# Last edge stage: the products of row vectors and edge directions computed by ScalarE in 64-column copies instead of by VectorE

## The chip, the cores and the metric

The kernel runs on one core of one Trainium2 chip. The metric is device time in microseconds (us) from start to end of one execution; several executions are made and their median counts. In the code and in the profile VectorE is DVE, ScalarE is ACT, TensorE is PE (its weight loads are PEld), GpSimd is POOL, and SyncE, which only issues loads here, is SP. All data is float32.

## The reference, cut to what matters

Four graph layers run one after the other over 3125 nodes and 53125 edges. The change touches the edge part of the last one:

```python
up0 = h0 @ W_up0                                   # per node, 64 channels
up1 = jnp.einsum('ncx,cd->ndx', h1, W_up1)         # per node, 64 channels x 3 directions
r = silu(silu(silu(edge_rbf @ M1) @ M2) @ M3)      # per edge
tpw = (r @ M4).reshape(-1, 4, C)                   # C = 64
x0, x1 = up0[snd], up1[snd]
sh0, sh1 = edge_sh[:, 0], edge_sh[:, 1:]           # 1 and 3 numbers per edge
m0e = tpw[:, 0] * x0 * sh0[:, None] + tpw[:, 3] * jnp.einsum('ecx,ex->ec', x1, sh1) * inv3
m1e = tpw[:, 1][:, :, None] * x0[:, :, None] * sh1[:, None, :] + tpw[:, 2][:, :, None] * x1 * sh0[:, None, None]
msg0 = segment_sum(m0e, rcv);  msg1 = segment_sum(m1e, rcv)
```

The part in question is the inner product `einsum('ecx,ex->ec', x1, sh1)`: three products per channel and edge, and their sum.

## The kernel before, in words

The program is a row of stages with a barrier between them; `edge_messages` is the one before the last. It works in steps. A step is a group of `GE = 512` edges, 4 tiles (`J = 4`) of 128 edges, one edge per partition. There are 132 steps in 33 rounds of `NB = 4`: each engine has a loop over rounds, and in its body the four steps of a round are written out. `front(k, i, b)` is the first part of step k (buffer `b` of 4), and it is issued one step ahead of the rest, so 133 fronts run for 132 steps.

What each engine does, in its own fixed order:

- **SP** loads of step k the sender indices, the receiver keys, the directions `sh` (4 numbers per edge) and the transposed `rbf`, once the last product of step k-4 (`m1`) is done. **POOL** waits for these loads and gathers the senders' rows, 4 indirect DMAs of 128 rows x 256 numbers into `rows[b]`.
- **PE**, in `front(k)`: three small matrix products `z0`, `z1`, `z2` (each needs the Silu of the one before), then `tp` (L1494), 4 matmuls that give the weights `tpw` in PSUM. Between them stand the scatter sums of step k-2 (`sums_of`, L1475): tiles 0 and 1 after z0, tile 2 after z1, tile 3 after z2. They need `m1` of that step. The last step of a round has its sums behind everything else of the round, all four tiles together, and the first front of a round carries none.
- **ACT**, in `front(k)`: the three Silus r0, r1, r2 (L1513), each when its z is there, and then four copies of 256 columns (L1519) that multiply the gathered rows with direction 0 (`by_sh0`), one per tile, with the edge's number as a scale per partition. Ahead of the copies it waits for the gathers, the loads and for `m1` of step k-2, whose buffer they overwrite. r0 of a step waits for tp of the step before.
- **DVE**, per step, in this order. `front(k+1)`: the receivers relative to the window (`rel`), the one-hot matrices `hot` (4 instructions), then `by_sh` (L1543: one instruction, 768 columns, the rows' three vector parts times the directions 1 to 3), then two additions `dot2` and `dot` (L1544, L1545). `products(k)` (L1558 to L1566): seven instructions that make the messages out of `tp`, `by_sh0`, `dot`, the rows and `sh`; the last is `m1`. `merge(k-1)` (L1573): the sums of step k-1 are added to the node totals. The merge of a round's last step stands at the end of the round.

Progress is told by counting semaphores (`Stages`), one per engine and part: `act.wait_ge(pe_f.sem, pe_f.at("tp", k - 1))` waits for stage tp of step k-1. `link` issues an instruction on DVE and makes DVE wait for its end. Steps are numbered in a round as 4 to 7 below, the next round begins with 8.

Of the kernel before, what the change touches and what calls it, by code (L numbers as in the profile page):

```python
# [5 lines left out]
ALU = mybir.AluOpType  # L6
ACT = mybir.ActivationFunctionType
# [5 lines left out]
P = 128  # L13
# [9 lines left out]
J = 4  # L23
# [17 lines left out]
C3 = 64  # L41
# [62 lines left out]
def settle(eng):  # L104

    eng.nop(nofuse=True)
# [1284 lines left out]
def edge_messages(nc, m, o, table, total):  # L1391
# [4 lines left out]
    with ExitStack() as ctx:  # L1396
# [3 lines left out]
        sem = lambda n: ctx.enter_context(nc.semaphore(f"e3_{n}"))  # L1400
        many = lambda n, s, d=F32: [one(f"{n}{b}", s, d) for b in range(NB)]
        idx, dst_c = many("idx", [P, J], I32), many("dst_c", [P, J])
        sh, rbf = many("sh", [P, J, 4]), many("rbf", [2 * D_EA16, GE // 2])
        rows = many("rows", [P, J, D])
        rel, hot = many("rel", [P, J]), many("hot", [P, J, P])
        by_sh = two("by_sh", [P, J, 3, C3])
        dot = two("dot", [P, J, C3])
        by_sh0 = two("by_sh0", [P, J, 4, C3])
# [6 lines left out]
        tp = [bank(f"tp{b}", J * D) for b in range(2)]  # L1415
# [1 line left out]
        weights_in, zeroed = sem("weights"), sem("zeroed")  # L1417
        loaded = [sem(f"loaded{b}") for b in range(NB)]
        gathered = [m.dma_sem(f"e3_gathered{b}") for b in range(NB)]
        pe_f, act_f = Stages(sem("mlp"), ["z0", "z1", "z2", "tp"]), Stages(sem("act"), ["r0", "r1", "r2", "by_sh0"])  # L1420
        pe_b = Stages(sem("sums"), ["sum"])
        dve_f = Stages(sem("dve_front"), ["rel", "hot", "by_sh", "dot2", "dot"])
        dve_b = Stages(sem("dve_back"), ["tp0", "tp3", "m0", "x0_part", "tp2", "tp1", "m1"])
        merges = Stages(sem("merges"), ["merged"])
        block = ctx.enter_context(nc.Block())
# [78 lines left out]
        @block.scalar  # L1504
        def _(act):
            act.sem_inc(act_f.sem, act_f.start)

            def front(k, i, b):
                for l in range(3):
                    if l == 0:  # L1510
                        act.wait_ge(pe_f.sem, pe_f.at("tp", k - 1))
                    act.wait_ge(pe_f.sem, pe_f.at(f"z{l}", k))
                    nc.scalar.activation(r[l][:, :], z[l % 2][:, 0:GE // 2], ACT.Silu).then_inc(act_f.sem, 1)  # L1513
                act.wait_ge(gathered[b], 16 * J * (i + 1))
                act.wait_ge(loaded[b], 64 * (i + 1))
                act.wait_ge(dve_b.sem, dve_b.at("m1", k - 2))
                settle(act)
                for j in range(J):
                    ins = nc.scalar.activation(by_sh0[b % 2][:, j, :, :].rearrange("p t c -> p (t c)"), rows[b][:, j, :], ACT.Copy, scale=sh[b][:, j, 0:1])  # L1519
                ins.then_inc(act_f.sem, 1)  # L1520
            drive(act, o, front, None)

        @block.vector
        def _(dve):
            for s in (dve_f, dve_b, merges):
                dve.sem_inc(s.sem, s.start)
            dve.wait_ge(zeroed, 5)

            def front(k, i, b):
                def link(name, ins):  # L1530
                    ins.then_inc(dve_f.sem, 1)
                    dve.wait_ge(dve_f.sem, dve_f.at(name, k))

                w = window_of(dve, o, k)
                dve.wait_ge(loaded[b], 64 * (i + 1))
                link("rel", nc.vector.tensor_scalar(rel[b][:, :], dst_c[b][:, :], m.base[:, bass.ds(w, 1)], None, ALU.subtract))
                dve.wait_ge(pe_b.sem, pe_b.at("sum", k - NB))
                for j in range(J):
                    ins = nc.vector.tensor_scalar(hot[b][:, j, :], m.iota[:, :], rel[b][:, j:j + 1], None, ALU.is_equal)
                ins.then_inc(dve_f.sem, 1)  # L1540
                dve.wait_ge(gathered[b], 16 * J * (i + 1))
                x = rows[b][:, :, :].rearrange("p j (t c) -> p j t c", t=4)
                link("by_sh", nc.vector.tensor_tensor(by_sh[b % 2][:, :, :, :], x[:, :, 1:4, :], sh[b][:, :, 1:4].unsqueeze(3).broadcast_to([P, J, 3, C3]), ALU.mult))  # L1543
                link("dot2", nc.vector.tensor_tensor(dot[b % 2][:, :, :], by_sh[b % 2][:, :, 0, :], by_sh[b % 2][:, :, 1, :], ALU.add))  # L1544
                nc.vector.tensor_tensor(dot[b % 2][:, :, :], dot[b % 2][:, :, :], by_sh[b % 2][:, :, 2, :], ALU.add).then_inc(dve_f.sem, 1)  # L1545

            def products(k, i, b):
                def link(name, ins):
                    ins.then_inc(dve_b.sem, 1)
                    dve.wait_ge(dve_b.sem, dve_b.at(name, k))  # L1550

                x = rows[b][:, :, :].rearrange("p j (t c) -> p j t c", t=4)
                t = tp[b % 2][:, :].rearrange("p (j t c) -> p j t c", j=J, t=4)
                dve.wait_ge(dve_f.sem, dve_f.at("dot", k))
                dve.wait_ge(act_f.sem, act_f.at("by_sh0", k))
                dve.wait_ge(pe_f.sem, pe_f.at("tp", k))
                dve.wait_ge(pe_b.sem, pe_b.at("sum", k - NB))
                nc.vector.tensor_tensor(message[b][:, :, 0, :], t[:, :, 0, :], by_sh0[b % 2][:, :, 0, :], ALU.mult).then_inc(dve_b.sem, 1)  # L1558
                link("tp3", nc.vector.scalar_tensor_tensor(scalar_part[:, :, :], t[:, :, 3, :], float(3 ** -0.5), dot[b % 2][:, :, :], ALU.mult, ALU.mult))
                nc.vector.tensor_tensor(message[b][:, :, 0, :], message[b][:, :, 0, :], scalar_part[:, :, :], ALU.add).then_inc(dve_b.sem, 1)  # L1560
                link("x0_part", nc.vector.tensor_tensor(x0_part[:, :, :], t[:, :, 1, :], x[:, :, 0, :], ALU.mult))
                nc.vector.tensor_tensor(message[b][:, :, 1:4, :], by_sh0[b % 2][:, :, 1:4, :],
                                        t[:, :, 2:3, :].broadcast_to([P, J, 3, C3]), ALU.mult).then_inc(dve_b.sem, 1)
                link("tp1", nc.vector.tensor_tensor(vector_part[:, :, :, :], x0_part[:, :, :].unsqueeze(2).broadcast_to([P, J, 3, C3]),
                                                    sh[b][:, :, 1:4].unsqueeze(3).broadcast_to([P, J, 3, C3]), ALU.mult))
                nc.vector.tensor_tensor(message[b][:, :, 1:4, :], message[b][:, :, 1:4, :], vector_part[:, :, :, :], ALU.add).then_inc(dve_b.sem, 1)  # L1566

            def merge(k, i, b):
                w = window_of(dve, o, k)
                dve.wait_ge(pe_b.sem, pe_b.at("sum", k))  # L1570
                dve.wait_ge(merges.sem, merges.at("merged", k - 1))
                a = total[:, bass.ds(w, 1), :].rearrange("p a c -> p (a c)")
                nc.vector.tensor_tensor(a, a, sums[b % 2][:, 0:D], ALU.add).then_inc(merges.sem, 1)  # L1573
            drive_late(dve, o, front, products, merge)


# [362 lines left out]
```

## Time and profile before

| | us |
|---|---|
| median of 3 runs | 8996.68 (8986.79 to 9008.76) |
| the profiled execution's own time | 8963.5 |
| its span in the profile | 8961.5 |
| the edge stage in the span | about 7482 to 8640 |

| whole span | busy us | share |
|---|---|---|
| PE | 5269.6 | 59% |
| DVE | 5176.9 | 58% |
| POOL | 4014.8 | 45% |
| PEld | 3652.4 | 41% |
| ACT | 1700.5 | 19% |

The mean granted clock of TensorE over the span is 0.683 of full speed. A share over the whole span is a mean over stages with different limits; the edge stage is about an eighth of the time and has to be read by itself. In a row of the timeline the first two numbers are the start in us from the span's start and the length in us; several instructions of one kind in a row are merged (`x4`), and a bracket tells how long the engine had been idle before it and whose work ended the wait.

### The profile page before, as it was taken

How to read it: one execution, taken by the hardware profiler on the slowest of the kernel's cores; microseconds unless marked ns; L12 is line 12 of the kernel's file. 1: busy time of each engine (PE TensorE's matmuls, PEld its weight loads, DVE VectorE, ACT ScalarE, POOL GpSimd, SP SyncE). 2: the span in 40 equal slices, each digit the busy share in tenths (PEclk: the TensorE clock that was granted, in tenths of full speed). 3: DMA queues.
4: the chain of work that ended last, by engine and by line, in shares of the span. 5: the costliest groups of instructions: out<-in, count | busy, mean ns of one | idle time of the engine just before them, and what ended most of it. 6: DMA issues, size and time to landing. Idle time of an engine off the chain costs nothing. (4 is left out here: it accounts for less than half of the span.)

```text
span 8961.5 us, 95724 instructions
## 1 busy us (share of the span) xinstructions
PE 5269.6 (59%) x16529; PEld 3652.4 (41%) x16529; DVE 5176.9 (58%) x12302; ACT 1700.5 (19%) x4627; POOL 4014.8 (45%) x3802
## 2 busy tenths in 40 slices
PE   5775558355445555565666682553455545777764
PEld 4663338245412222244444372553333443444343
DVE  3332224666568888843666236664677725888854
ACT  0001110000045555532333100000000012333320
POOL 6771000455554444425666302666555534444420
PEclk8886665555578888876666655555666667888875
DMA  4441010244343333312333101433555512222210
GB/s 124 132 132 58 37 40 7 50 77 77 70 109 98 99 97 98 98 48 67 83 83 83 57 22 37 85 86 75 136 143 140 143 55 83 67 65 66 66 35 15
DMA packets 534327, 703.79 MB, mean 79 GB/s; under 512 B 303006, under 2 KB 345472, under 8 KB 534027
## 3 DMA queue, kind: packets, MB, share of 16 engines
q0 software_dynamic: 199632, 515.96, 20.9%
q1 hardware_dynamic: 303841, 186.54, 9.3%
q10 hardware_dynamic: 30816, 0.89, 0.2%
q14 instruction: 28, 0.23, 0.0%
q8 instruction: 10, 0.16, 0.0%
HBM read 649.14 MB, written 49.78 MB: 78 GB/s over the span
## 5 line engine op out<-in xcount | busy, mean ns | idle before, releaser
L801 PE MATMUL a_sums<-a_rows,ident 128*128 128x256 f32 (+1 forms) x3008 | 1460.3, 649 | 666.0 <-DVE a_rows L891 509.1
L788 POOL DMA_INDIRECT a_rows<-source,a_idx x1032 | 1205.6, 1168 | 990.3 <-DMA a_idx<-by_dst_slots 716.7
L801 PEld LDWEIGHTS a_sums<-a_rows,ident 128*128 128x128 f32 x3008 | 839.2, 287 | 1292.1 <-DVE a_rows L891 580.3
L859 DVE TENSOR_TENSOR a_mixed<-a_rows,own 128x1024 f32<-128x1024 f32 (+1 forms) x379 | 603.5, 1592 | 613.4 <-issue 233.2
L803 PE MATMUL a_sums<-a_old,ident 128*128 128x256 f32 (+1 forms) x752 | 456.5, 702 | 852.1 <-DVE a_old L897 554.1
L824 ACT ACTIVATE a_rows<-a_rows,a_score 128x128 f32<-128x128 f32 (+1 forms) x2580 | 865.1, 412 | 23.9
L1459 POOL DMA_INDIRECT e_rows<-table_up,e_idx x532 | 545.1, 1025 | 603.9 <-DMA e_rbf<-in_rbf_t 472.4
L788 POOL DMA_INDIRECT a_rows<-table_kv,a_idx x484 | 512.4, 1059 | 390.6 <-DMA a_idx<-by_row_slots 272.0
L803 PEld LDWEIGHTS a_sums<-a_old,ident 128*128 128x128 f32 x752 | 176.2, 269 | 1053.8 <-DVE a_old L897 660.4
L647 POOL DMA_INDIRECT by_dst_slots<-sd_pair,sd_place_i x440 | 450.9, 1025 | 327.2 <-issue 121.6
L356 POOL DMA_INDIRECT e_rows<-in_x,e_idx x532 | 503.7, 947 | 162.0 <-issue 151.4
L647 POOL DMA_INDIRECT by_row_slots<-sr_pair,sr_place_i x416 | 432.7, 1040 | 239.0 <-issue 116.0
L373 PE MATMUL e_sums<-e_rows,e_hot 128*128 128x256 f32 x1056 | 351.3, 492 | 220.6 <-DMA e_rows<-in_x,e_idx 186.5
L1475 PE MATMUL e_sums<-e_message,e_hot 128*128 128x256 f32 x1056 | 342.1, 442 | 183.5 <-DVE e_message L1566 183.5
L814 ACT ACT_TABLE_LOAD x2 | 2.6, 1283 | 2281.7 <-POOL a_top L781 2281.7
L673 PE MATMUL sd_at<-sd_run,sd_hot_t 128*128 128x26 f32 x880 | 209.7, 395 | 357.7 <-DVE sd_run L704 357.7
L673 PE MATMUL sr_at<-sr_run,sr_hot_t 128*128 128x26 f32 x832 | 198.2, 395 | 272.0 <-DVE sr_run L704 272.0
L373 PEld LDWEIGHTS e_sums<-e_rows,e_hot 128*128 128x128 f32 x1056 | 244.0, 242 | 276.9 <-DMA e_rows<-in_x,e_idx 93.4
L673 PEld LDWEIGHTS sd_at<-sd_run,sd_hot_t 128*128 128x128 f32 x880 | 196.0, 328 | 371.4 <-DVE sd_run L704 371.4
L831 ACT COPY total<-a_sums 128x256 f32 (+1 forms) x376 | 167.0, 444 | 914.9 <-PE a_sums L803 914.6
L1494 PE MATMUL e_tp<-e_m,e_r 128*128 128x512 f32 x532 | 318.4, 729 | 30.1 <-ACT e_r L1513 16.7
L1475 PEld LDWEIGHTS e_sums<-e_message,e_hot 128*128 128x128 f32 x1056 | 217.9, 217 | 281.9 <-DVE e_message L1566 247.8
(404 smaller groups left out, 10079.2 us busy)
## 6 DMA issues: line engine op xcount, KB each, us to landing
sd_row_r<-by_dst_key_in SPq DMA_DIRECT2D x110, 256.0 KB
sd_lo_r<-by_dst_key_in_lo SPq DMA_DIRECT2D x110, 256.0 KB
sr_row_r<-by_row_key_in SPq DMA_DIRECT2D x104, 256.0 KB
sr_lo_r<-by_row_key_in_lo SPq DMA_DIRECT2D x104, 256.0 KB
e_attr<-in_ea SPq DMA_DIRECT2D x133, 128.0 KB
a_rows<-source,a_idx POOLq DMA_INDIRECT x1032, 3.6
e_rows<-in_x,e_idx POOLq DMA_INDIRECT x532, 2.8
e_rows<-table_up,e_idx POOLq DMA_INDIRECT x532, 2.8
```

The lines of the kernel that those rows point to most:

```text
L356: pool.indirect_dma_start(out=rows[b][:, j, :], out_offset=None, in_=table, in_offset=bass.IndirectOffsetOnAxis(ap=idx[b][:, j:j + 1], axi ...
L373: mm = nc.tensor.matmul(sums[b][:, 0:W], hot[b][:, j, :], rows[b][:, j, 0:W], start=(j == 0), stop=(j == J - 1))
L647: pool.indirect_dma_start(out=o.slots, out_offset=bass.IndirectOffsetOnAxis(ap=place_i[b][:, j:j + 1], axis=0), in_=pair[b][:, j, 1:2], in ...
L673: mm = nc.tensor.matmul(at[b][:, j * WX:(j + 1) * WX], hot_t[b][:, j, :], run[b][:, j, :], start=True, stop=True)
L788: pool.indirect_dma_start(out=rows[b][:, j, :], out_offset=None, in_=table, in_offset=bass.IndirectOffsetOnAxis(ap=idx[b][:, j:j + 1], axi ...
L801: nc.tensor.matmul(sums[b % 2][:, 0:W], m.ident[:, :], rows[b][:, j, value:value + W], start=(j == 0), stop=False)
L803: nc.tensor.matmul(sums[b % 2][:, 0:W], m.ident[:, :], old[b % 2][:, :], start=False, stop=True).then_inc(sum_s.sem, 1)
L824: ins = nc.scalar.activation(span, span, ACT.Copy, scale=score[b][:, j, h:h + 1])
L859: link("mixed", nc.vector.tensor_tensor(mixed[:, :, :], rows[b][:, :, 0:W], here, ALU.max if att is not None else ALU.mult))
L1459: pool.indirect_dma_start(out=rows[b][:, j, :], out_offset=None, in_=table, in_offset=bass.IndirectOffsetOnAxis(ap=idx[b][:, j:j + 1], axi ...
L1475: mm = nc.tensor.matmul(sums[b % 2][:, 0:D], hot[b][:, j, :], message[b][:, j, :, :].rearrange("p t c -> p (t c)"), start=(j == 0), stop=( ...
L1494: mm = nc.tensor.matmul(tp[b % 2][:, c * 2 * D:(c + 1) * 2 * D], r[2][:, c * P:(c + 1) * P], weights[3][:, :], start=True, stop=True)
```

## The change

ACT now makes the three products with the directions 1 to 3 too: `scaled(j)` issues for tile j three copies of 64 columns (scale = the edge's direction 1, 2 or 3) and the copy of 256 columns with direction 0. `scaled(0)` and `scaled(1)` stand between r0 and r1, `scaled(2)` between r1 and r2, `scaled(3)` after r2. The waits for the gathers, the loads and `m1` of step k-2 move with them, to the place behind r0. On DVE the instruction `by_sh` is gone from `front(k+1)`, and the two additions move from `front(k+1)` into `products(k)`, ahead of its first product, behind a new wait for ACT's `by_sh` of step k.

```diff
-        pe_f, act_f = Stages(sem("mlp"), ["z0", "z1", "z2", "tp"]), Stages(sem("act"), ["r0", "r1", "r2", "by_sh0"])
+        pe_f, act_f = Stages(sem("mlp"), ["z0", "z1", "z2", "tp"]), Stages(sem("act"), ["r0", "r1", "r2", "by_sh"])
-        dve_f = Stages(sem("dve_front"), ["rel", "hot", "by_sh", "dot2", "dot"])
+        dve_f, dots_s = Stages(sem("dve_front"), ["rel", "hot"]), Stages(sem("dots"), ["dot2", "dot"])
...
             def front(k, i, b):
+                def scaled(j):
+                    for x in range(1, 4):
+                        nc.scalar.activation(by_sh[b % 2][:, j, x - 1, :], rows[b][:, j, x * C3:(x + 1) * C3], ACT.Copy, scale=sh[b][:, j, x:x + 1])
+                    return nc.scalar.activation(by_sh0[b % 2][:, j, :, :].rearrange("p t c -> p (t c)"), rows[b][:, j, :], ACT.Copy, scale=sh[b][:, j, 0:1])
+
                 for l in range(3):
                     if l == 0:
                         act.wait_ge(pe_f.sem, pe_f.at("tp", k - 1))
                     act.wait_ge(pe_f.sem, pe_f.at(f"z{l}", k))
                     nc.scalar.activation(r[l][:, :], z[l % 2][:, 0:GE // 2], ACT.Silu).then_inc(act_f.sem, 1)
-                act.wait_ge(gathered[b], 16 * J * (i + 1))
-                act.wait_ge(loaded[b], 64 * (i + 1))
-                act.wait_ge(dve_b.sem, dve_b.at("m1", k - 2))
-                settle(act)
-                for j in range(J):
-                    ins = nc.scalar.activation(by_sh0[b % 2][:, j, :, :].rearrange("p t c -> p (t c)"), rows[b][:, j, :], ACT.Copy, scale=sh[b][:, j, 0:1])
-                ins.then_inc(act_f.sem, 1)
+                    if l == 0:
+                        act.wait_ge(gathered[b], 16 * J * (i + 1))
+                        act.wait_ge(loaded[b], 64 * (i + 1))
+                        act.wait_ge(dve_b.sem, dve_b.at("m1", k - 2))
+                        settle(act)
+                        scaled(0)
+                        scaled(1)
+                    if l == 1:
+                        scaled(2)
+                scaled(3).then_inc(act_f.sem, 1)
...
-                dve.wait_ge(gathered[b], 16 * J * (i + 1))
-                x = rows[b][:, :, :].rearrange("p j (t c) -> p j t c", t=4)
-                link("by_sh", nc.vector.tensor_tensor(by_sh[b % 2][:, :, :, :], x[:, :, 1:4, :], sh[b][:, :, 1:4].unsqueeze(3).broadcast_to([P, J, 3, C3]), ALU.mult))
+
+            def dots(k, i, b):
...
+                dve.wait_ge(act_f.sem, act_f.at("by_sh", k))
                 link("dot2", nc.vector.tensor_tensor(dot[b % 2][:, :, :], by_sh[b % 2][:, :, 0, :], by_sh[b % 2][:, :, 1, :], ALU.add))
-                nc.vector.tensor_tensor(dot[b % 2][:, :, :], dot[b % 2][:, :, :], by_sh[b % 2][:, :, 2, :], ALU.add).then_inc(dve_f.sem, 1)
+                nc.vector.tensor_tensor(dot[b % 2][:, :, :], dot[b % 2][:, :, :], by_sh[b % 2][:, :, 2, :], ALU.add).then_inc(dots_s.sem, 1)
...
-                dve.wait_ge(dve_f.sem, dve_f.at("dot", k))
-                dve.wait_ge(act_f.sem, act_f.at("by_sh0", k))
+                dots(k, i, b)
                 dve.wait_ge(pe_f.sem, pe_f.at("tp", k))
                 dve.wait_ge(pe_b.sem, pe_b.at("sum", k - NB))
                 nc.vector.tensor_tensor(message[b][:, :, 0, :], t[:, :, 0, :], by_sh0[b % 2][:, :, 0, :], ALU.mult).then_inc(dve_b.sem, 1)
+                dve.wait_ge(dots_s.sem, dots_s.at("dot", k))
```

How the instructions of ACT stand in one step of the loop, before (e_r<-e_z are the Silus, e_by_sh<-e_rows,e_sh the scaled copies):

```order
L1512 ISA
L1513 ACTIVATE e_r<-e_z 128x256
L1512 REGISTER_ALU
L1513 ACTIVATE e_r<-e_z 128x256
L1512 REGISTER_ALU
L1513 ACTIVATE e_r<-e_z 128x256
L1514 ISA
L1516 ISA
L1519 ACTIVATE e_by_sh<-e_rows,e_sh 128x256 x4
```

and in the changed kernel:

```order
L1518 ACTIVATE e_r<-e_z 128x256
L1522 ISA
L1511 ACTIVATE e_by_sh<-e_rows,e_sh 128x64 x3
L1512 ACTIVATE e_by_sh<-e_rows,e_sh 128x256
L1511 ACTIVATE e_by_sh<-e_rows,e_sh 128x64 x3
L1512 ACTIVATE e_by_sh<-e_rows,e_sh 128x256
L1517 REGISTER_ALU
L1518 ACTIVATE e_r<-e_z 128x256
L1511 ACTIVATE e_by_sh<-e_rows,e_sh 128x64 x3
L1512 ACTIVATE e_by_sh<-e_rows,e_sh 128x256
L1517 REGISTER_ALU
L1518 ACTIVATE e_r<-e_z 128x256
```

The second Silu now stands behind eight copies, the third behind four more; the last four copies follow the third Silu.

DVE in one step of the loop, from the relative receivers to the third product, before:

```order
L1536 TENSOR_SCALAR e_rel<-e_dst_c,base 128x4
L1532 ISA
L1537 REGISTER_ALU
L1539 TENSOR_SCALAR e_hot<-iota,e_rel 128x128 x4
L1543 TENSOR_TENSOR e_by_sh<-e_rows,e_sh 128x768
L1532 REGISTER_ALU
L1544 TENSOR_TENSOR e_dot<-e_by_sh 128x256
L1532 REGISTER_ALU
L1545 TENSOR_TENSOR e_dot<-e_dot,e_by_sh 128x256
```

and in the changed kernel, beginning with the additions:

```order
L1556 TENSOR_TENSOR e_dot<-e_by_sh 128x256
L1557 TENSOR_TENSOR e_dot<-e_dot,e_by_sh 128x256
L1569 TENSOR_TENSOR e_message<-e_tp,e_by_sh 128x4x64
L1570 REGISTER_ALU
L1571 SCALAR_TENSOR_TENSOR e_scalar_part<-e_tp,e_dot 128x256
```

The 768-column product is gone, and the additions stand directly ahead of the first product, one instruction away from the first reader of `dot`.

## Rows read from the trace of the kernel before

**Rows 1.** Engines' busy time, the edge stage: window, us, busy (x instructions), clock, DMA

```profile
7482.30:8640.00 1157.70, 890.87 (x2386) 468.35 (x2386) 980.69 (x2120) 367.11 (x932) 545.10 (x532) 0.87 0.25 65
```

**Rows 2.** Waits of DVE in 7500 to 8640: total us, times, longest

```profile
DVE total L1573 <- PE e_sums L1475: 73.0, 33, 3.5
DVE e_rel L1536 <- issue: 59.2, 98, 1.0
```

**Rows 3.** Timeline of DVE, the last merge of the first and of the last round

```profile
7529.97 0.42 DVE L1573 TENSOR_TENSOR total<-total,e_sums 128x256 f32 x1 [1.87 <-PE e_sums L1475]
...
8639.97 0.42 DVE L1573 TENSOR_TENSOR total<-total,e_sums 128x256 f32 x1 [2.35 <-PE e_sums L1475]
```

**Rows 4.** Timeline of DVE, one round from last merge to last merge

```profile
8225.83 0.42 DVE L1573 TENSOR_TENSOR total<-total,e_sums 128x256 f32 x1 [3.48 <-PE e_sums L1475]
...
8233.55 0.96 DVE L1566 TENSOR_TENSOR e_message<-e_message,e_vector_part 128x768 f32<-128x768 f32 x1
...
8235.56 0.95 DVE L1543 TENSOR_TENSOR e_by_sh<-e_rows,e_sh 128x768 f32<-128x768 f32 x1
8236.55 0.42 DVE L1544 TENSOR_TENSOR e_dot<-e_by_sh 128x256 f32<-128x256 f32 x1
...
8240.78 0.96 DVE L1566 TENSOR_TENSOR e_message<-e_message,e_vector_part 128x768 f32<-128x768 f32 x1
...
8248.92 0.96 DVE L1566 TENSOR_TENSOR e_message<-e_message,e_vector_part 128x768 f32<-128x768 f32 x1
...
8256.99 0.96 DVE L1566 TENSOR_TENSOR e_message<-e_message,e_vector_part 128x768 f32<-128x768 f32 x1
...
8260.15 0.42 DVE L1573 TENSOR_TENSOR total<-total,e_sums 128x256 f32 x1 [1.87 <-PE e_sums L1475]
```

**Rows 5.** Timeline of ACT, the same round

```profile
8226.37 0.38 ACT L1513 ACTIVATE e_r<-e_z 128x256 f32<-128x256 f32 x1 [7.54 <-PE e_z L1488]
...
8233.56 0.38 ACT L1513 ACTIVATE e_r<-e_z 128x256 f32<-128x256 f32 x1 [2.73 <-PE e_z L1488]
...
8237.40 0.39 ACT L1513 ACTIVATE e_r<-e_z 128x256 f32<-128x256 f32 x1 [0.85 <-PE e_z L1488]
8237.68 1.69 ACT L1519 ACTIVATE e_by_sh<-e_rows,e_sh 128x256 f32<-128x256 f32 x4
8240.55 0.38 ACT L1513 ACTIVATE e_r<-e_z 128x256 f32<-128x256 f32 x1 [1.18 <-PE e_z L1488]
```

**Rows 6.** Timeline of PE, the same round

```profile
8229.36 3.54 PE L1494 MATMUL e_tp<-e_m,e_r 128*128 128x512 f32 x4 [0.56 <-ACT e_r L1513]
...
8237.91 1.98 PE L1494 MATMUL e_tp<-e_m,e_r 128*128 128x512 f32 x4
8239.82 0.69 PE L1488 MATMUL e_z<-e_rbf,e_m 32*128 32x256 f32 x2
...
8258.01 2.00 PE L1475 MATMUL e_sums<-e_message,e_hot 128*128 128x256 f32 x8 [1.39 <-DVE e_message L1566]
```

**Rows 7.** Timeline of ACT, scaled copies of 128 columns in an earlier stage

```profile
3006.33 2.44 ACT L824 ACTIVATE a_rows<-a_rows,a_score 128x128 f32<-128x128 f32 x8
```

**Rows 8.** Groups of ACT's instructions by form: busy us, mean ns of one

```profile
L824 ACT ACTIVATE a_rows<-a_rows,a_score 128x128 f32<-128x128 f32 x2064 | 631.0, 389 | 12.0
```

**Rows 9.** Timeline of PE, a tp at the lower clock

```profile
8018.13 3.78 PE L1494 MATMUL e_tp<-e_m,e_r 128*128 128x512 f32 x4 [0.56 <-ACT e_r L1513]
```

**Rows 10.** Timeline of ACT, the r0 that follows it

```profile
8023.09 0.38 ACT L1513 ACTIVATE e_r<-e_z 128x256 f32<-128x256 f32 x1 [3.49 <-PE e_z L1488]
```

**Rows 11.** PE's busy time by window: us, busy, granted clock, DMA share, GB/s

```profile
8018.00:8028.00 10.00, 9.57 (x17) 0.51 0.21 57
```

**Rows 12.** Timeline of POOL, last gather of step 8

```profile
8243.13 0.95 POOL L1459 DMA_INDIRECT e_rows<-table_up,e_idx  x1 [0.31 <-issue]
```

**Rows 13.** The tile of gathered rows: its DMAs from issue to landing

```profile
DMA to landing us min/median/max: 2.6/2.8/3.7
```

**Rows 14.** Timeline of ACT, the stage's first copies

```profile
7493.18 1.71 ACT L1519 ACTIVATE e_by_sh<-e_rows,e_sh 128x256 f32<-128x256 f32 x4 [0.90 <-DMA e_rows<-table_up,e_idx]
```

More of the change, by code:

```diff
@@ L1524, in _ @@
         def _(dve):
-            for s in (dve_f, dve_b, merges):
+            for s in (dve_f, dots_s, dve_b, merges):
                 dve.sem_inc(s.sem, s.start)
@@ L1540, in front, with link @@
                 ins.then_inc(dve_f.sem, 1)
-                dve.wait_ge(gathered[b], 16 * J * (i + 1))
-                x = rows[b][:, :, :].rearrange("p j (t c) -> p j t c", t=4)
-                link("by_sh", nc.vector.tensor_tensor(by_sh[b % 2][:, :, :, :], x[:, :, 1:4, :], sh[b][:, :, 1:4].unsqueeze(3).broadcast_to([P, J, 3, C3]), ALU.mult))
+            def dots(k, i, b):
+                def link(name, ins):
+                    ins.then_inc(dots_s.sem, 1)
+                    dve.wait_ge(dots_s.sem, dots_s.at(name, k))
+                dve.wait_ge(act_f.sem, act_f.at("by_sh", k))
                 link("dot2", nc.vector.tensor_tensor(dot[b % 2][:, :, :], by_sh[b % 2][:, :, 0, :], by_sh[b % 2][:, :, 1, :], ALU.add))
-                nc.vector.tensor_tensor(dot[b % 2][:, :, :], dot[b % 2][:, :, :], by_sh[b % 2][:, :, 2, :], ALU.add).then_inc(dve_f.sem, 1)
+                nc.vector.tensor_tensor(dot[b % 2][:, :, :], dot[b % 2][:, :, :], by_sh[b % 2][:, :, 2, :], ALU.add).then_inc(dots_s.sem, 1)
             def products(k, i, b):
```

## The prediction

> **What bounds the kernel now.** The change touches one stage, so I first cut the stage out. The table of busy time by window [rows 1] shows for its 1157.7 us DVE busy 980.7, PE 890.9, ACT only 367.1 and POOL 545.1. DVE is nearly full; what keeps it from being full is in its waits [rows 2]: 73.0 us in 33 waits, one per round, for the sums of PE that the round's last merge needs, and short gaps of instruction issue. So DVE sets the pace, and once per round PE does.
>
> The timeline of DVE gives the round [rows 4]. From the end of one last merge (8226.25) to the end of the next (8260.57) are 34.32 us. I call the first moment 0. The four `m1` end at 8.26, 15.49, 23.63 and 31.70. Then PE does the last sums, from 8258.01 [rows 6], and the merge ends 2.56 later. Over all rounds the mean is longer: (8639.97 - 7529.97) / 32 = 34.69 [rows 3], because in some rounds TensorE's clock is low during the sums (3.48 us of waiting in one round, 1.87 in the next [rows 4]).
>
> **What the change takes from DVE.** `by_sh` starts at 8235.56 and the addition behind it at 8236.55: 0.99 us per step [rows 4]. The additions stay, in another place. One other instruction stands between the second addition and its reader, so its new wait costs nothing. By themselves, DVE's `m1` would end at 7.27, 13.51, 20.66 and 27.74.
>
> **What it puts on ACT.** The four copies of 256 columns take 1.69 from first start to last end, one alone 0.495, so they follow each other every 0.40 [rows 5]. Eight copies of 128 columns take 2.44, one 0.389, so every 0.293 [rows 7, 8]. The trace has no scaled copy of 64 columns. Above it is bounded by the 128-column spacing, 0.293; below by 0.19, if 64 columns fewer saved as much as the 128 between the two rows did (0.105). In proportion they save 0.053, which gives 0.24; I take that, since it is the line through the two nearest rows, and keep 0.19 and 0.293 as ends. A `scaled(j)` then costs 3 x 0.24 + 0.40 = 1.12. ACT issues 4 x 1.12 + 3 Silus, some 5.4 us per step: less than DVE's 7.1, so work alone does not make ACT the bound.
>
> **The new chain.** What counts is where the copies stand. Before, r1 waited for PE alone; now it stands behind eight copies. Link by link, for one step:
>
> - r0 to its first copy 0.29 (a Silu at 8237.40, the copies at 8237.68 [rows 5]), then two `scaled`, 2.24: r1 starts 2.53 after r0. PE's sums and z1 lie beside that.
> - r1 to r2: 0.29 + 1.12 = 1.41. PE's z2 is just covered (the same link took 1.24 before).
> - r2 to tp 0.51 (8237.40 to 8237.91); tp to the next r0 2.64 (to 8240.55) [rows 5, 6].
>
> That is 7.09 per step, against DVE's 6.24, 7.15 and 7.08 in the later steps. DVE and the chain ACT-PE-ACT become almost equally long, and the round has four tp but also an end that only the chain has. Where the clock is low, the link from tp to r0 is longer: 4.20 in this round (8229.36 to 8233.56 [rows 5, 6]), 4.96 in another [rows 9, 10]. Each of the 32 rounds has one such tp, its first; the links are 4.03 to 4.97 and 4.42 in the mean. In the second of these rounds the granted clock is 0.51, that is the 1.2 GHz level, over 10 us [rows 11].
>
> The new round, clock as before: r0 of step 5 at 0.12; three steps of 7.09 = 21.27; 1.78 more for the slow tp; 4.45 from r0 of step 8 to its tp. tp of step 8 starts at 27.62. The last sums stand behind it on PE, 1.91 later (tp to the next PE work, 8237.91 to 8239.82 [rows 6]): 29.53. DVE's last m1 (27.74) is there by then; **the sums now wait for tp and no longer for DVE**. They and the merge take 2.56, the rounds with a slow clock in the sums add the same 0.37 as before (34.69 - 34.32): 32.46. The gain per round is 34.69 - 32.46 = 2.23, over 33 rounds 74 us. Of the 131 us that DVE gives up (132 x 0.99), a good half arrives.
>
> **What else moves.** The wait for the gathers now stands ahead of r1, and with it z1, z2, tp and all of PE's later work. In a round the tightest is step 8: its gathers begin when m1 of step 4 is done (8234.51), the last is issued at 8243.13 [rows 12] and lands 2.8 later, at most 3.7 [rows 13], so 11.4 to 12.3 after m1. In the new round that is 18.7 to 19.6; ACT asks at 21.7 or later. Covered by 2 us, price 0. The wait for m1 of step k-2 asks for 7.27, 13.51 and 20.66, and r0 of steps 6, 7 and 8 ends at 9.4, 16.5 and 23.5: 0. The queues of SP and POOL are as before. Nothing covers the first step: its first copies had to wait until 7493.18 for the gather [rows 14], and r1 and tp now come behind that; tp starts about 5 us later than it did, DVE's own spare time takes half: 2.5 us lost, once.
>
> Sum: 74 - 2.5 = 71. The profiled execution took 8963.5 and would take 8892; the median of the runs is 33 above that execution, and the prediction is for the median: 8996.7 - 71 = **8926**.
>
> **A rule against it.** By the rows, a product of 768 columns costs DVE 0.95 [rows 4] and the twelve copies cost ACT 12 x 0.24 = 2.9. The Trainium skill, ScalarE: Activation LUTs, section Rules for kernel authors, says to put multiplications on VectorE, not ScalarE. By that rule the sum would end at the loss of the third rival; by the rows it stays, since ACT has 790 us of idle time in the stage and DVE 177 [rows 1].
>
> **Rivals.**
>
> *The clock stays up.* In the new order PE runs tp of the last step and its sums without the wait for DVE that stands between them now (1.39 us of idle time in the round shown [rows 6]). If that wait is what brings the clock down in the first tp, 1.78 and 0.37 vanish. The sums would then start at 27.80, when DVE's m1 has ended, the round would be 30.36, the gain 4.33 x 33 - 2.5 = 140: 8857. Against it: PE gets a new idle stretch of about 1.8 us between z1 and z2 of the round's first front, just ahead of that tp, and before, the shorter gaps there, 0.56 ahead of tp, did not keep it up [rows 6]. The Trainium skill, TensorE: Matmul & The Clock Gate, section Why this matters for your kernels, says that a long idle gap between bursts of matmuls puts the clock down; by its rule the shorter gap before the sums speaks for this rival. The trace agrees only in part: the clock falls in the middle of matmuls here. Chance 0.16.
>
> *Copies cost more.* 36 copies of 64 columns lie on the round's chain. At the 128-column spacing they add 36 x 0.053 = 1.9, the gain is 0.3 x 33 - 2.5 = 8, which is no difference: 8988. With this I count every small fixed cost of the same size, such as a wait after each group. Chance 0.10.
>
> *ACT becomes the bound and it is slower.* If a 64-column copy does not overlap with the next, it costs what its record would last: 0.389 less 0.053, 0.336. The chain has 36 x 0.096 = 3.5 more per round, the round 35.9, the loss 1.24 x 33 + 2.5 = 43: 9040. It decides from 0.24 + 2.16 / 36 = 0.30 per copy on. For it: the placing in front of r1. Against it: both copy widths in the trace overlap. Chance 0.05.
>
> *The product does not leave DVE's path.* DVE could wait for ACT's copies or tp instead. Step 6's tp ends at 15.3 and DVE's additions for it begin at about 15.5; the slack is small, but a wait there would be short and DVE has 1.8 us to spare at the round's end. 8996, chance 0.04.
>
> **How the numbers follow.** The forecast as summed has 0.65. The point 8926 is its value. The range reaches down to the clock rival (8857) and up to the forecast with copies at about 0.28 (36 x 0.04 x 33 = 48 more, 8973); the cheap end, 0.19, would give 59 less and lies inside. A difference of 0.2% (18 us) is about what a measurement of this kernel can tell from none, so faster means under 8979. Forecast, clock rival and half of the dearer copies give 0.86 faster; the other half and the rival without effect, 0.08, same; slower 0.06, with a share of what I have not seen.
>
> **What would show it.** Right: the stage 70 us shorter; DVE without `by_sh` and 126 us less busy there; r0 to r1 at 2.5 us; the last sums of a round ended by PE itself (tp) and no longer by DVE's message; the mean distance of last merges 32.5; the first tp of each round still at 3.4 to 3.8 us; copies of 64 columns 0.24 apart. Wrong: DVE idle for ACT's `by_sh` in every step (copies dearer), ACT idle for the gathers, or the granted clock of the stage far from 0.87.

## The result and the profile after

| | before | after |
|---|---|---|
| median of the runs, us | 8995.78 (8986.79 to 9008.76, 4 runs) | 8925.09 (8922.09 to 8930.34, 4 runs) |
| ratio, with its 95% interval | | 0.9921 [0.9904, 0.9938] |
| span of the profiled execution | 8961.5 | 8928.3 |
| edge stage in it, first load to the end of the last merge | 1158.05 | 1075.64 |
| mean distance of last merges of a round | 34.69 | 32.00 |

The change makes the kernel 71 us faster, and the prediction was 8926. That the medians agree to 1 us is luck: the edge stage alone became 82.4 us shorter, and the rest of the program took 7852.7 us in this profile against 7803.5 before. That rest is the same code; further down a second profile of the same changed kernel has 7790.5 there, and in the nine other kernels of this document it takes 7793 to 7814. Only the edge stage is therefore compared between profiles.

The stage's busy time by window, to be read against [rows 1] (us, PE, PEld, DVE, ACT, POOL busy with their counts, granted clock, DMA share, GB/s):

```profile
7531.00:8604.00 1073.00, 838.59 (x2386) 445.55 (x2386) 853.24 (x1984) 720.28 (x2528) 546.46 (x532) 0.90 0.27 71
```

DVE has lost 127 us of work, ACT has gained 353 of busy records (which overlap), POOL is unchanged. The waits of DVE in the stage, against [rows 2] (total us, times, longest):

```profile
DVE total L1585 <- PE e_sums L1475: 113.8, 46, 3.4
...
DVE e_rel L1544 <- issue: 59.5, 98, 1.0
DVE e_dot L1556 <- ACT e_by_sh L1512: 8.5, 2, 7.7
DVE e_message L1569 <- PE e_tp L1494: 3.5, 2, 1.9
```

The new wait for ACT's copies holds DVE back in two steps only, the first two of the stage. What has grown is the wait for PE's sums, from 73.0 to 113.8 us and from 33 waits to 46: 33 stand ahead of the last merge of a round, the 13 others ahead of its first. Part of what DVE gave up came back as idle time before the merges. Where it comes from shows on ACT. One step and the beginning of the next, in the timeline of ACT:

```profile
8101.42 0.38 ACT L1518 ACTIVATE e_r<-e_z 128x256 f32<-128x256 f32 x1 [3.20 <-PE e_z L1488]
8101.70 0.81 ACT L1511 ACTIVATE e_by_sh<-e_rows,e_sh 128x64 f32<-128x64 f32 x3
8102.42 0.50 ACT L1512 ACTIVATE e_by_sh<-e_rows,e_sh 128x256 f32<-128x256 f32 x1
...
8103.94 0.36 ACT L1518 ACTIVATE e_r<-e_z 128x256 f32<-128x256 f32 x1
...
8105.31 0.37 ACT L1518 ACTIVATE e_r<-e_z 128x256 f32<-128x256 f32 x1
...
8108.45 0.38 ACT L1518 ACTIVATE e_r<-e_z 128x256 f32<-128x256 f32 x1 [1.66 <-PE e_z L1488]
```

r1 follows r0 after 2.52 us, r2 follows r1 after 1.37, and neither has an idle time ahead of it: each stands behind copies, not behind PE. The next r0 comes 7.03 after the first. Three copies of 64 columns take 0.81 or 0.82 from first start to last end, one 0.337 in the mean, so they are 0.24 apart. The end of the round and the first front of the next, on PE:

```profile
8119.88 1.98 PE L1494 MATMUL e_tp<-e_m,e_r 128*128 128x512 f32 x4 [0.27 <-ACT e_r L1518]
8121.69 1.89 PE L1475 MATMUL e_sums<-e_message,e_hot 128*128 128x256 f32 x8
8123.51 0.69 PE L1488 MATMUL e_z<-e_rbf,e_m 32*128 32x256 f32 x2
8124.77 0.67 PE L1488 MATMUL e_z<-e_r,e_m 128*128 128x256 f32 x2 [0.57 <-ACT e_r L1518]
8127.28 0.81 PE L1488 MATMUL e_z<-e_r,e_m 128*128 128x256 f32 x2 [1.84 <-ACT e_r L1518]
8128.66 3.78 PE L1494 MATMUL e_tp<-e_m,e_r 128*128 128x512 f32 x4 [0.57 <-DVE e_x_part L1573]
```

Before, the eight sums waited for DVE's message, idle for 1.39 us in the round of [rows 6]. Now they follow tp with no idle time, and DVE's last message had been finished since 8120.54:

```profile
8119.58 0.96 DVE L1578 TENSOR_TENSOR e_message<-e_message,e_vector_part 128x768 f32<-128x768 f32 x1
8120.45 0.41 DVE L1585 TENSOR_TENSOR total<-total,e_sums 128x256 f32 x1
8123.73 0.42 DVE L1585 TENSOR_TENSOR total<-total,e_sums 128x256 f32 x1 [2.87 <-PE e_sums L1475]
```

The distances of last merges fall in two groups. In 20 of 32 rounds they are 31.3 to 31.6 us, in 12 they are 32.9: there PE's slow stretch after the first tp lasts into the next front, whose r1 then follows r0 after 2.86 us instead of 2.51.

### The profile page after: what moved, and what is told of

It reads as the page before. It is cut to its first block and busy times, and to the rows that moved or that the text cites. A ratio compares the mean times of both kernels' runs of the same rounds, so it can differ in the third digit from the quotient of the medians.

```text
span 8928.3 us, 96955 instructions
## 1 busy us (share of the span) xinstructions
PE 5220.7 (58%) x16529; PEld 3629.3 (41%) x16529; DVE 5046.2 (57%) x12167; ACT 2053.8 (23%) x6223; POOL 4021.6 (45%) x3802
## 5 line engine op out<-in xcount | busy, mean ns | idle before, releaser
L1511 ACT ACTIVATE e_by_sh<-e_rows,e_sh 128x64 f32<-128x64 f32 x1596 | 433.7, 337 | 4.4 <-DMA e_rows<-table_up,e_idx 4.4
L814 ACT ACTIVATE a_score<-a_score 128x20 f32<-128x20 f32 (+2 forms) x379 | 83.6, 221 | 1165.8 <-DVE a_score L879 1165.6
```

The source lines that it names most:

```text
L1511: nc.scalar.activation(by_sh[b % 2][:, j, x - 1, :], rows[b][:, j, x * C3:(x + 1) * C3], ACT.Copy, scale=sh[b][:, j, x:x + 1])
```

## The experiments

Two readings were to be told apart. **The chain:** DVE's work is only the floor, and the round ends when the chain of ACT and PE has brought tp of its last step; the copies in front of the Silus lie on it. **VectorE alone:** the time follows DVE's work, and where the copies stand does not matter. Each kernel is compared by its ratio to the kernel before on the same chip (medians of before: 8957.69, 8957.68 and 8967.89 in the three sets), and by the mean distance of last merges in its profile.

| kernel | median us | ratio to before [95%] | stage us | distance us | slow first tp, of 33 | clock in stage |
|---|---|---|---|---|---|---|
| before | 8995.78 | 1 | 1158.1 | 34.69 | 32 | 0.87 |
| change | 8925.09 | 0.9921 [0.9904, 0.9938] | 1075.6 | 32.00 | 33 | 0.90 |
| change again | 8881.60 | 0.9919 [0.9906, 0.9933] | 1075.3 | 32.00 | 33 | 0.90 |
| groups 1, 1, 2 | 8825.72 | 0.9857 [0.9841, 0.9873] | 1021.9 | 30.46 | 22 | 0.92 |
| groups 0, 0, 4 | 8829.35 | 0.9859 [0.9843, 0.9875] | 1029.7 | 30.73 | 19 | 0.94 |
| no 64-column copies | 8828.56 | 0.9859 [0.9843, 0.9874] | 1020.4 | 30.43 | 20 | 0.92 |
| three more copies | 9025.55 | 1.0078 [1.0061, 1.0095] | 1221.8 | 36.39 | 33 | 0.84 |
| DVE makes the product too | 8974.63 | 1.0018 [1.0009, 1.0028] | 1172.8 | 35.01 | 33 | 0.85 |
| first front 0, 0, 4 | 8833.00 | 0.9861 [0.9845, 0.9877] | 1032.9 | 30.71 | 7 | 0.92 |
| groups 0, 2, 2 | 8905.21 | 0.9949 [0.9933, 0.9966] | 1109.3 | 33.04 | 33 | 0.87 |
| first 2, 1, 1; rest 1, 1, 2 | 8831.82 | 0.9859 [0.9840, 0.9878] | 1032.7 | 30.70 | 33 | 0.87 |
| first 0, 0, 4; rest 1, 1, 2 | 8818.59 | 0.9838 [0.9821, 0.9856] | 1022.0 | 30.43 | 15 | 0.93 |

"Groups a, b, c" is the number of `scaled` between r0 and r1, between r1 and r2, and after r2; the change has 2, 1, 1. A front is one `front(k)`; the first front of a round is that of its second step, and its tp is the "first tp". It is called slow when its four matmuls take over 2.3 us (at the full clock 1.98, at the low level up to 3.78).

### One, one, two

```diff
                         settle(act)
                         scaled(0)
-                        scaled(1)
                     if l == 1:
-                        scaled(2)
+                        scaled(1)
+                scaled(2)
                 scaled(3).then_inc(act_f.sem, 1)
```

> Edit: of the four groups of copies, one stands between r0 and r1, one between r1 and r2, two after r2 (the change has two, one, one). Theory 'chain': in the changed kernel the round ends when ACT-PE-ACT's chain has brought tp of the last step, because two groups stand in front of r1. Here the chain's step is 1.4 + 1.4 + 0.5 + 2.6 = 5.9 us, less than VectorE's 7.1, so the last sums wait for VectorE again, the distance of last merges falls from 32.0 to 30.3 to 30.8 us, and the time by 33 x 1.2 to 1.7 = 40 to 56 us against the changed kernel, to about 8877. Rival 'VectorE alone': the change gains what VectorE loses and the place of the copies does not matter: 8925, distance 32.0. Rival 'number of copies': their cost is in ACT's work and not in its place: 8925 as well.

Measured: ratio 0.9857 against 0.9919 for the change in the same set, 56 us faster than the change; distance 30.46. The work is the same to the instruction, so "VectorE alone" and "number of copies" are out. The same place in the round, on PE and on DVE:

```profile
8005.54 1.98 PE L1494 MATMUL e_tp<-e_m,e_r 128*128 128x512 f32 x4 [0.26 <-ACT e_r L1518]
8008.01 1.99 PE L1475 MATMUL e_sums<-e_message,e_hot 128*128 128x256 f32 x8 [0.49 <-DVE e_message L1578]
```

```profile
8006.99 0.96 DVE L1578 TENSOR_TENSOR e_message<-e_message,e_vector_part 128x768 f32<-128x768 f32 x1
8007.87 0.41 DVE L1585 TENSOR_TENSOR total<-total,e_sums 128x256 f32 x1
8010.15 0.42 DVE L1585 TENSOR_TENSOR total<-total,e_sums 128x256 f32 x1 [1.87 <-PE e_sums L1475]
```

The sums wait for DVE's message again, as before the change. The first tp is slow in 22 rounds, yet no round is longer than 30.56 us: with this shorter chain a slow tp costs nothing that shows.

### All behind

```diff
-                    if l == 0:
-                        act.wait_ge(gathered[b], 16 * J * (i + 1))
...
-                        scaled(0)
-                        scaled(1)
-                    if l == 1:
-                        scaled(2)
-                scaled(3).then_inc(act_f.sem, 1)
+                act.wait_ge(gathered[b], 16 * J * (i + 1))
...
+                for j in range(J):
+                    ins = scaled(j)
+                ins.then_inc(act_f.sem, 1)
```

> Edit: all four groups of copies, and the waits ahead of them, stand after r2, as the four copies did before the change. Theory 'chain': r0 to r1 and r1 to r2 fall back to 1.24 us each, but r0 of the next step must wait for the copies, 0.3 + 4.5 = 4.8 us after r2; the step is 7.25 us in the fast links and 7.4 where the clock is low, since the copies cover the longer tp. tp of the last step comes at 25.0 us of the round and its end at 26.9, before VectorE's last m1 (27.7): distance 30.3 to 30.8, time about 8880. If by_sh of a step comes too late for VectorE's additions, VectorE shows idle time for ACT and the distance is 31 or more. Rival 'VectorE alone': 8925.

Measured: ratio 0.9859, distance 30.73. r0 to r1 and r1 to r2 are 1.22 to 1.25 us in three steps of four, tp to the next r0 4.23. Most rounds take 30.43, one in three 31.4. In this kernel DVE has the idle time that the expectation named, for ACT's copies in ten steps:

```profile
DVE total L1582 <- PE e_sums L1475: 57.9, 31, 1.9
...
DVE e_dot L1553 <- ACT e_by_sh L1512: 8.1, 10, 0.8
```

These ten waits lie in the ten long rounds, one in each.

### No 64-column copies

```diff
-                    for x in range(1, 4):
-                        nc.scalar.activation(by_sh[b % 2][:, j, x - 1, :], rows[b][:, j, x * C3:(x + 1) * C3], ACT.Copy, scale=sh[b][:, j, x:x + 1])
...
-                link("dot2", nc.vector.tensor_tensor(dot[b % 2][:, :, :], by_sh[b % 2][:, :, 0, :], by_sh[b % 2][:, :, 1, :], ALU.add))
-                nc.vector.tensor_tensor(dot[b % 2][:, :, :], dot[b % 2][:, :, :], by_sh[b % 2][:, :, 2, :], ALU.add).then_inc(dots_s.sem, 1)
+                link("dot2", nc.vector.tensor_tensor(dot[b % 2][:, :, :], by_sh0[b % 2][:, :, 1, :], by_sh0[b % 2][:, :, 2, :], ALU.add))
+                nc.vector.tensor_tensor(dot[b % 2][:, :, :], dot[b % 2][:, :, :], by_sh0[b % 2][:, :, 3, :], ALU.add).then_inc(dots_s.sem, 1)
```

> Leaves out: the products of the row vectors with directions 1 to 3 (the additions take the products with direction 0 in their place); everything else as in the change. It prices the 64-column copies as a whole. Theory 'chain': r0 to r1 falls from 2.5 to 1.3 us, the chain is shorter than VectorE's step, the round ends by VectorE: distance 30.3 to 30.8, about 8877, the same as the run with groups placed one, one, two. Rival 'VectorE alone': no difference from the change, 8925. If it is far below 8877, the copies cost in a way that their place does not explain, for instance by slowing VectorE's instructions.

Measured: 0.9859 and 30.43, the same as with one, one, two. So in the change the 64-column copies as a whole cost 1.6 us per round, and in the better place nothing that can be measured: ACT has the time for them.

### The change again

> The changed kernel, unaltered. In its first profile the edge stage (first load to last merge) is 82 us shorter than before, the medians differ by 71 us. If the rest of the program differs by chance from run to run, this run's edge stage is again 1075 to 1077 us, while the rest varies by tens of us between profiles; the time is 8925 within 10. If the change makes another stage slower, that stage is longer by the same amount in this profile too.

Measured: the stage takes 1075.31 us (1075.64 in the first profile), and 12 of its rounds take 32.9 us and 20 take 31.3 to 31.6, as there. The median is 8881.60, not the expected 8925 within 10; but here the kernel before has 8957.69, also about 38 less than in the first set, and the ratio is the same. The rest of the program took 7790.5 us, 62 less than in the first profile, and 7803.5 in the profile of the kernel before. So no profile shows that the change slows another stage; what lies outside the edge stage varies by tens of us from profile to profile.

### Three more copies

```diff
                         settle(act)
+                        for x in range(1, 4):
+                            nc.scalar.activation(spare[:, x - 1, :], rows[b][:, 0, x * C3:(x + 1) * C3], ACT.Copy, scale=sh[b][:, 0, x:x + 1])
                         scaled(0)
                         scaled(1)
```

> Edit: the change with three more copies of 64 columns ahead of the first group, between r0 and r1, into a tile that nobody reads. Theory 'chain': each costs its 0.24 us on the chain, 0.72 per step; r0 to r1 goes from 2.53 to 3.25 us, and over the four steps of a round the distance of last merges from 32.0 to 34.7 to 34.9 us: 33 x 2.8 = 92 us slower than the change, back to about the time before. Rival 'VectorE alone' (ACT is a third idle in the stage): no difference.

Measured: 1.0078, that is 140 us slower than the change in that set's scale (9025.55 against 0.9919 x 8957.68 = 8885), distance 36.39 instead of 34.7 to 34.9. The sign and the mechanism are those of the chain: r0 to r1 is 3.25 us in the mean, as forecast. The size is not: 4 x 0.72 = 2.9 of the 4.4 us are the copies. The rest goes with the clock. Besides the first tp of a round, 11 of the 33 third and 11 of the 33 fourth are slow here, which in the change none is; behind the first tp r0 comes after 4.89 us instead of 4.51, behind the third after 3.19 instead of 2.64, and the last sums after 2.37 instead of 1.82. The granted clock of the stage is 0.84:

```profile
7480.00:8699.00 1219.00, 917.91 (x2386) 476.46 (x2386) 861.39 (x1985) 816.25 (x2927) 563.81 (x532) 0.84 0.24 62
```

### The product on both engines

```diff
-        dve_f, dots_s = Stages(sem("dve_front"), ["rel", "hot"]), Stages(sem("dots"), ["dot2", "dot"])
+        dve_f, dots_s = Stages(sem("dve_front"), ["rel", "hot", "again"]), Stages(sem("dots"), ["dot2", "dot"])
...
                 ins.then_inc(dve_f.sem, 1)
+                dve.wait_ge(gathered[b], 16 * J * (i + 1))
+                x = rows[b][:, :, :].rearrange("p j (t c) -> p j t c", t=4)
+                link("again", nc.vector.tensor_tensor(vector_part[:, :, :, :], x[:, :, 1:4, :], sh[b][:, :, 1:4].unsqueeze(3).broadcast_to([P, J, 3, C3]), ALU.mult))
```

> Edit: the change, and VectorE makes its 768-column product as well, in its old place, into a tile that is overwritten before it is read; ACT's copies and the additions stay as changed. Theory 'chain': VectorE's last m1 of a round is back at 31.7 us, later than the chain's 29.5, so it sets the round: distance 34.3 us, and ACT's copies cost nothing there; the time is that of before within 15 us. A rival by which copies cost whatever VectorE does: 34.3 plus up to 1.6 us, up to 50 us slower than before.

Measured: 1.0018, 17 us over before, just outside the 15 expected; distance 35.01 (34.69 before), most rounds 34.7. The 0.4 us over 34.3 are DVE's own: here 1.08 us pass from the product to the addition, against 0.99 in [rows 4], four times a round.

```profile
8017.56 0.95 DVE L1551 TENSOR_TENSOR e_vector_part<-e_rows,e_sh 128x768 f32<-128x768 f32 x1
8018.64 0.43 DVE L1559 TENSOR_TENSOR e_dot<-e_by_sh 128x256 f32<-128x256 f32 x1
```

With DVE slow again, the same copies in the same two-one-one order cost nothing that this run can tell. They cost only what the chain stands out over DVE.

### The first front of a round

```diff
+                n = (0, 0, 0, 4) if b == 1 else (0, 2, 3, 4)
                 for l in range(3):
...
+                    for j in range(n[l], n[l + 1]):
+                        ins = scaled(j)
```

Behind Silu `l` stand the groups `n[l]` to `n[l + 1] - 1`; `b == 1` is the first front of a round.

> Edit: only in the first front of each round, the one without sums on PE, all four groups stand after r2; the other fronts are as changed. The longest idle stretch of PE in that front falls from 1.84 us to about 0.6. Theory 'chain': tp of this front starts 1.4 us earlier, r0 of the next step about 7.4 us after the first r0 instead of 8.95; distance 30.4 to 30.7 us, 43 to 53 us faster than the change. Theory 'the idle stretch brings the clock down': the first tp is slow in about 20 of 33 rounds, as with groups one, one, two, instead of in all 33. If it is slow in all 33 still, the clock is lowered by something else.

Measured: 0.9861, distance 30.71, as expected. From r0 of the first front to the next r0 are 7.42 us instead of 8.95. The first tp is slow in 7 rounds, fewer than the 20 expected. These seven rounds take 31.6 us, the others 30.4 to 30.7: with two groups in front of the second Silu of the other fronts, the low clock costs 1.1 us in these rounds. On PE, where it is fast:

```profile
8026.79 1.92 PE L1475 MATMUL e_sums<-e_message,e_hot 128*128 128x256 f32 x8
8028.64 0.69 PE L1488 MATMUL e_z<-e_rbf,e_m 32*128 32x256 f32 x2
8029.90 0.67 PE L1488 MATMUL e_z<-e_r,e_m 128*128 128x256 f32 x2 [0.56 <-ACT e_r L1519]
8031.14 0.67 PE L1488 MATMUL e_z<-e_r,e_m 128*128 128x256 f32 x2 [0.56 <-ACT e_r L1519]
```

This is the only kernel with neither an idle stretch ahead of the sums nor one of 1.84 us behind them, and it is the one whose first tp is fast most often. In four kernels with a wait ahead of the sums but short gaps behind them it is slow 15 to 22 times. That the stretches close to the tp decide is not shown by this: the kernel before has such a wait and gaps of 0.56 us behind it, like three of these four, and is slow 32 times. Nor does the clock stay up when the first tp is fast. In 21 of this kernel's 26 other rounds it falls later, in the sums of step 4, ahead of which PE was idle for 1.6 to 1.9 us, and there it costs nothing that shows:

```profile
8006.17 1.39 PE L1475 MATMUL e_sums<-e_message,e_hot 128*128 128x256 f32 x4 [1.63 <-DVE e_message L1577]
8007.35 1.06 PE L1488 MATMUL e_z<-e_r,e_m 128*128 128x256 f32 x2
8008.20 1.06 PE L1475 MATMUL e_sums<-e_message,e_hot 128*128 128x256 f32 x2
...
8014.40 0.59 PE L1488 MATMUL e_z<-e_r,e_m 128*128 128x256 f32 x2
8014.83 0.59 PE L1475 MATMUL e_sums<-e_message,e_hot 128*128 128x256 f32 x2
```

```profile
8007.00:8010.00 3.00, 3.00 (x8) 2.06 (x7) 2.90 (x9) 3.00 (x11) 0.00 (x0) 0.50 0.17 33
```

The granted clock of the stage is 0.92, against 0.90 in the change.

### None, two, two

The edit is `n = (0, 0, 2, 4)` for every front.

> Edit: no group between r0 and r1, two between r1 and r2, two after r2. Theory 'chain': it is the number of copies in front of the last Silu that counts, not that they stand behind the first: r0 to r1 1.24, r1 to r2 2.53, r2 to tp 0.5, tp to r0 2.64, 6.9 us per step against 7.0 in the change; distance 31.3 to 31.9. Rival 'the wait for r1 (and what PE does beside it) is the cost': distance 30.4 to 30.8, as with groups one, one, two.

Measured: 0.9949, distance 33.04: outside both expectations, and slower than the change. The timeline of ACT in a round's second front shows why:

```profile
8028.61 0.38 ACT L1519 ACTIVATE e_r<-e_z 128x256 f32<-128x256 f32 x1 [2.87 <-PE e_z L1488]
8031.47 0.38 ACT L1519 ACTIVATE e_r<-e_z 128x256 f32<-128x256 f32 x1 [2.48 <-PE e_z L1488]
...
8033.98 0.36 ACT L1519 ACTIVATE e_r<-e_z 128x256 f32<-128x256 f32 x1
```

Between r0 and r1 PE has work of its own, two tiles of sums and z1; here at the low clock that takes 2.86 us and ACT idles 2.48 of it. The copies that filled that stretch in the change now come after it: 2.51 more up to r2. My expectation had taken 1.24 for r0 to r1, from the first front, which has no sums; the others have 1.49 at the high clock. In the mean the four steps' links from r0 to r0 are 8.98, 8.09, 7.13, and up to tp of the last 4.5. **Not the number of copies in front of the last Silu counts, but how much of them does not lie beside PE's work.**

### The first front as changed, the rest one, one, two, and the reverse

The edits are `n = (0, 2, 3, 4) if b == 1 else (0, 1, 2, 4)` and `n = (0, 0, 0, 4) if b == 1 else (0, 1, 2, 4)`.

> Edit: the first front of each round is as changed (two groups between r0 and r1, one, one), the other fronts have one, one, two. It parts the clock from the chain: PE has its idle stretch of 1.8 us again, but the chain of the other steps is 5.9 us and has time to spare. Theory 'the idle stretch in the first front brings the clock down': the first tp is slow in nearly all 33 rounds, more often than with one, one, two everywhere (21), and the granted clock of the stage is lower than 0.92. Theory 'chain': this costs no time: distance 30.4 to 30.7 us. If the clock by itself costs time, the distance is 31 or more.

> Edit: first front with all groups behind r2, the other fronts one, one, two: the shortest idle stretches of PE in the first front and the shortest chain in the rest. Theory 'chain': VectorE sets the round in every case, distance 30.4 to 30.5, equal to one, one, two everywhere within 0.2%. Theory of the idle stretch: the first tp is slow in 20 rounds or fewer; if the wait of the last sums matters too, more often than the 7 rounds of the kernel whose sums follow tp without a wait.

Measured: 0.9859 with distance 30.70, and 0.9838 with 30.43. In the first kernel the stretch of 1.84 us is back, the first tp is slow in all 33 rounds and the clock of the stage is 0.87, against 0.92 with one, one, two everywhere:

```profile
7472.00:8503.00 1031.00, 863.33 (x2386) 448.75 (x2386) 852.60 (x1985) 730.51 (x2528) 562.29 (x532) 0.87 0.28 74
```

Between this kernel and one, one, two everywhere only the place of the first front's groups differs, so the order with the idle stretch is what makes the first tp slow in 33 rounds instead of 22 and lowers the clock of the stage. What this costs is small when the chain has room: most rounds still take 30.4, and seven take 31.6, in which the low clock lasts into the sums of step 4 and DVE's first merge of the round has to wait:

```profile
8118.47 0.42 DVE L1584 TENSOR_TENSOR total<-total,e_sums 128x256 f32 x1 [0.98 <-PE e_sums L1475]
```

This kernel also parts the two causes of the change's 1.54 us over one, one, two. Its clock is no better than the change's (0.87 against 0.90) and its first tp as slow, and still it gains 1.30 of them: that much is the chain by itself. The 0.24 left are its seven rounds of 31.6 us (7 x 1.2 over 32 rounds is 0.26), and they go with the clock.

The second kernel has the shortest time of all, 8818.59, and no round over 30.54. Its interval overlaps that of one, one, two, run in another set, so the two are not told apart by the medians; their stages, 1022.0 and 1021.9 us, are equal.

## Why the prediction was right

Its claim was that a good half of DVE's saving arrives, because a chain through ACT and PE takes over as the bound. By its steps:

- **DVE's saving, 0.99 us per step.** Right: hot to the addition is direct now, and 127 us of work are gone. The kernel without 64-column copies has rounds of 30.43, so DVE alone would have given 4.26 us per round (the clock rival's sum had 4.33).
- **0.24 us per 64-column copy.** Right, 0.24. The line through 256 and 128 columns held.
- **The chain.** Links forecast and measured in the mean: r0 to r1 2.53 and 2.55; r1 to r2 1.41 and 1.41; r2 to tp 0.51 and 0.50; tp to r0 2.64 and 2.64; with the slow clock 4.42 and 4.51. That the sums wait for tp and not for DVE: right, seen in the rows and turned back by moving one group.
- **The distance, 32.46 forecast, 32.00 measured.** The one term of weight that failed is the 0.37 us for rounds with slow sums, "the same as before". It is gone: the eight sums take 1.89 us in every round, where before 12 of 33 took over 2.3. Tp to the sums is 1.82, not 1.91, and the sums to the end of the merge 2.46, not 2.56; the sums take 1.89 us where they follow tp without idle time, 1.99 in the kernels where PE waits ahead of them. Against this, the low clock costs more than its one term: the second front's r0 to r0 takes 7.26, not 7.09. Summed from the measured links: 0.09 + 8.95 + 7.26 + 7.02 + 4.41 + 1.82 + 2.46 = 32.01.
- **The start, 2.5 us.** Too small. From the first load to the end of the first round's last merge were 48.05 us before and are 51.68 now, though a round is 2.69 shorter: 6.3 us lost. I had counted only the first tp; the second step's copies and tp are late as well:

```profile
7545.38 0.43 DVE L1556 TENSOR_TENSOR e_dot<-e_by_sh 128x256 f32<-128x256 f32 x1 [7.67 <-ACT e_by_sh L1512]
...
7547.85 0.42 DVE L1569 TENSOR_TENSOR e_message<-e_tp,e_by_sh 128x256 f32<-128x256 f32 x1 [1.58 <-PE e_tp L1494]
...
7554.26 0.42 DVE L1556 TENSOR_TENSOR e_dot<-e_by_sh 128x256 f32<-128x256 f32 x1 [0.83 <-ACT e_by_sh L1512]
...
7557.08 0.42 DVE L1569 TENSOR_TENSOR e_message<-e_tp,e_by_sh 128x256 f32<-128x256 f32 x1 [1.93 <-PE e_tp L1494]
```

- **The stage, 71 forecast, 82 measured** (33 x 2.69 - 6.3): 15 us more from the rounds, 4 less from the start. That the medians differ by just 71 is luck, since the rest of the program varies by more than the 11 us between.
- **The rule against it.** The Trainium skill, ScalarE: Activation LUTs, section Rules for kernel authors, says to put multiplications on VectorE and not on ScalarE. For the product by itself the trace agrees: twelve copies are 2.9 us of ScalarE's time, where VectorE took 0.99. For the kernel it does not: moving the product pays, since VectorE was the bound. Three more copies per step turn it into a loss, by 0.78% [0.61, 0.95].
- **The rivals.** The clock did not stay up: the wait ahead of the sums was gone, the idle stretch between z1 and z2 was there, 1.84 us, and the first tp was slow in 33 of 33 rounds. The time of that rival was reachable in another way, by taking the copies out of r1's path: it named 4.3 us per round, and one, one, two gains 4.2. The two rivals with dearer copies are out by the 0.24 us. The last one, by which DVE would wait for ACT or tp, held in the first two steps of the stage alone.

What stays open: why the first tp is slow in one round and not in another with equal idle stretches around it. Slow and fast rounds come in blocks there; without 64-column copies, for example, it is slow in eight of the first nine rounds and then fast in six. Open as well is why the kernel before has it slow 32 times with no stretch over 0.57 us between its sums and the tp.

## What to carry to other kernels

When work is taken off the engine that sets the pace, first look what the next longest chain is, link by link, and where in it the receiving engine has idle time beside another engine's work: the same twelve copies cost 53 us with two groups in front of the second Silu and nothing one place further on. An engine that is a third idle can still be on the chain; its share of busy time does not tell. A sum over a round's links can help to choose the placement before it is built, if each link is taken from the front that it stands for: it was right for one, one, two and for all behind, and over 1 us too low for none, two, two, where one link came from the front without sums, and for three more copies, where the clock fell more often.

## What the runs showed of the hardware

The granted clock fell after short idle stretches of PE. In the change, the longest one from the end of the first round to the end of the last is 1.85 us, and the clock was at its low level in every round. The first tp was slow in 33 of 33 rounds in the change, with groups none, two, two, and with the first front 2, 1, 1 and the rest 1, 1, 2; all three have a stretch of 1.8 us between the last sums and that tp. One round of the change:

```profile
8124.00:8128.00 4.00, 1.59 (x5) 0.60 (x4) 2.88 (x11) 3.76 (x14) 2.15 (x3) 0.96 0.15 47
8128.00:8137.00 9.00, 8.43 (x15) 4.23 (x15) 8.67 (x19) 4.76 (x18) 2.82 (x3) 0.50 0.18 49
8137.00:8150.00 13.00, 11.49 (x37) 6.49 (x36) 10.75 (x28) 9.49 (x35) 7.38 (x8) 0.96 0.34 88
```

PE is busy for 1.59 of the 4 us ahead (0.96 of the full 2.4 GHz granted), then almost always busy for 9 us at 0.50, the 1.2 GHz level, and only then back. Where the chain had time to spare (first front 2, 1, 1, rest 1, 1, 2) it cost 1.2 us in seven rounds of 32 and nothing in the others; where the chain was the bound, it lengthened it by 1.9 us in the mean of the rounds (4.51 against 2.64 from tp to r0). The stretch is not the whole cause: without it, with gaps of 0.57 us at most between the sums and the tp, the first tp was still slow in 7 to 32 of 33 rounds.
